# Edge runs joined block by block, and deformable gathers written out, in a four-stage metaformer kernel

## What was changed

Three things are changed.

First, runs are joined inside `edge_states`. VectorE now works out, before the final scans of a block, each run's last group by itself: `closing` (0 for edges of the run's last target, else a very negative number; made at the end of the sort) masks the others, an exponential and one more product of messages give the sums, two transposes on TensorE bring maxima and sums of 128 runs into 20 partitions, two scans over them with a value carried over from the block before (`run_m`, `run_v`) join them, and a transpose back gives each run the maximum and the sums that it starts with (`carry`). Which runs go on is told by `opens` and `closes`, the first and last target of each run. The steps that VectorE counts in a block (`N_STEPS`) go from 19 to 52. `stitch_runs`, the tables `ends` and `carry`, the gather "gc" and its part of `edge_ends` and `graph_gates` are gone.

Second, ten blocks are fixed (eight with an image, two without), and the rest are done singly, all in buffer 0, with `single` as the semaphore that frees it. The count is the number of blocks that hold edges that count, less ten, at least 1.

Third, the gathers of `deform` are written out for all tiles, take their indices straight from `index`, and the copy to `ibuf` is gone.

```diff
+            sp.wait_ge(out_ready, 9)
+            sp.dma_start(ordered(d["closing"]), closing).then_inc(stored, 16)
...
+                dve.wait_ge(source_out, 16)
+                dve.wait_ge(out_ready, 6)
+                so(dve.tensor_tensor(by_run(closing), by_run(target), one(closes[:, :]).to_broadcast([128, R, RUN]),
+                                     ALU.is_equal))
+                dve.tensor_scalar(closing, closing, -1.0, BIG, ALU.add, ALU.mult).then_inc(out_ready, 1)
...
-            with pool.Fori(0, TILES // BUFS) as i:
-                for b in range(BUFS):
-                    t = BUFS * i + b
+            for t in range(TILES):
+                b = t % BUFS
+                if t >= BUFS:
                     pool.wait_ge(tap_mm, TAPS * (t + 1))
-                    pool.sem_inc(turns, 1)
-                    pool.tensor_copy(ibuf[:, b, :], index[:, bass.ds(t, 1), :]).then_inc(i_done, 1)
-                    pool.wait_ge(i_done, t + 1)
-                    pool.sem_inc(turns, 1)
-                    for k in range(TAPS):
-                        pool.indirect_dma_start(
-                            out=patches[:, b, k, :], out_offset=None, in_=table,
-                            in_offset=bass.IndirectOffsetOnAxis(ap=ibuf[:, b, k:k + 1], axis=0)).then_inc(in_[b], 16)
+                for k in range(TAPS):
+                    pool.indirect_dma_start(
+                        out=patches[:, b, k, :], out_offset=None, in_=table,
+                        in_offset=bass.IndirectOffsetOnAxis(ap=index[:, t, k:k + 1], axis=0)).then_inc(in_[b], 16)
...
-            st(dve.tensor_scalar(iblk[:, 0:1], iblk[:, 0:1], IMAGES // 2 + 1, None, ALU.max))
+            st(dve.tensor_scalar(iblk[:, 0:1], iblk[:, 0:1], -FIXED, 1, ALU.add, ALU.max))
...
+            def edges(s, b, free, n):
                 one = bass.ds(s, 1)
-                sp.wait_ge(used, s + 1)
+                sp.wait_ge(free, n)
...
+                sp.dma_start(closing[:, b:b + 1, :], blocks(d["closing"])[:, one, :]).then_inc(edge_in[b], 16)
                 sp.dma_start(A[:, b:b + 1, :, :], placed[:, one, :, :]).then_inc(edge_in[b], 16)
-
-            with sp.Fori(0, EARLY) as i:
+                for k, ids in enumerate((d["opens"], d["closes"][0:RUNS])):
+                    sp.dma_start(run_ids[:, b:b + 1, k:k + 1], of_run(ids)[:, one, :]).then_inc(edge_in[b], 16)
+                sp.wait_ge(ids_used, s + 1)
+                for k, ids in enumerate((d["opens"], d["closes"][0:RUNS], d["closes"][1:RUNS + 1])):
+                    sp.dma_start(row_ids[:, k:k + 1, :], ids.rearrange("(s p) -> s p", p=128)[one, :]
+                                 .rearrange("(a s) p -> a s p", a=1).to_broadcast([ROWS, 1, 128])).then_inc(ids_in, 16)
...
+            def join_runs(s):
+                pe.wait_ge(ends_done, 2 * s + 2)
+                nc.tensor.transpose(ps[0:ROWS, BANK_H, CHUNK:512], tops[:, :], core.ident[:, :])
+                nc.tensor.transpose(ps[0:ROWS, BANK_H + 1, CHUNK:512], vals[:, :], core.ident[:, :]).then_inc(ends_mm, 1)
+                pe.wait_ge(run_done, s + 1)
+                pe.sem_inc(turns, 1)
+                for k, x in enumerate((run_m, run_v)):
+                    tr = nc.tensor.transpose(ps[:, BANK_H, CHUNK + k * ROWS:CHUNK + (k + 1) * ROWS], x[:, 0:128],
+                                             core.ident[0:ROWS, 0:ROWS])
+                tr.then_inc(back_mm, 1)
+                pe.wait_ge(carried, s + 1)
...
+                for k, x in enumerate((w, drop[:, :, :], w, decay)):
+                    act.wait_ge(act_in, 4 * s + k + 1)
...
+            with pool.Fori(0, more(pool)) as j:
+                edges(0, FIXED // 2 + j, single, j + 1)
...
+                dve.wait_ge(edge_in[b], 80 * (use + 1))
+                st.mark(dve.tensor_scalar(reset[:, :], same[:, b, :], -1.0, BIG, ALU.add, ALU.mult))
+                st(dve.tensor_tensor(goes_on[:, :], run_ids[:, b, 0:1], run_ids[:, b, 1:2], ALU.is_equal))
+                st.mark(dve.tensor_copy(opening[:, 0:1], goes_on[:, :]))
+                st(dve.tensor_tensor_scan(out=opening[:, 1:], data0=same[:, b, 1:], data1=same[:, b, 1:],
...
+                dve.wait_ge(ids_in, 48 * (s + 1))
+                st.mark(dve.tensor_tensor(row_reset[:, :], row_ids[:, 0, :], row_ids[:, 1, :], ALU.is_equal))
+                st(dve.tensor_tensor(run_val[:, :], row_ids[:, 0, :], row_ids[:, 2, :], ALU.is_equal))
+                dve.sem_inc(ids_used, 1)
...
+                last = m[:, :, RUN:RUN + 1]
+                st(dve.tensor_scalar(minus[:, :].rearrange("p (h a) -> p h a", a=1), last, -1.0, None, ALU.mult))
+                for h in range(HEADS):
+                    ins = dve.scalar_tensor_tensor(out=w[:, h, :], in0=e[:, h, :], scalar=minus[:, h:h + 1],
+                                                   in1=closing[:, b, :], op0=ALU.add, op1=ALU.add)
+                    if h < HEADS - 1:
+                        st.mark(ins)
+                ins.then_inc(act_in, 1)
+                st.mark(dve.tensor_copy(tops[:, 0:HEADS].rearrange("p (h a) -> p h a", a=1), last))
+                st(dve.tensor_copy(tops[:, HEADS:].rearrange("p (h e) -> p h e", h=HEADS),
+                                   last.to_broadcast([128, HEADS, GE])))
+                dve.sem_inc(ends_done, 1)
...
+                dve.wait_ge(act_out, 4 * s + 1)
+                messages()
+                st.mark(dve.tensor_reduce(vals[:, 0:HEADS], w, AX.X, ALU.add))
+                st(dve.tensor_reduce(vals[:, HEADS:], msg, AX.X, ALU.add))
+                dve.sem_inc(ends_done, 1)
+
+                dve.wait_ge(ends_mm, s + 1)
+                run_top, run_sum = ps[0:ROWS, BANK_H, CHUNK:512], ps[0:ROWS, BANK_H + 1, CHUNK:512]
+                st(dve.tensor_tensor_scan(out=run_m[:, 1:], data0=row_reset[:, :], data1=run_top,
+                                          initial=run_m[:, 0:1], op0=ALU.add, op1=ALU.max))
+                st.mark(dve.tensor_tensor(drop[:, 0, :], run_top, run_m[:, 1:], ALU.subtract))
+                st(dve.tensor_tensor(drop[:, 1, :], run_m[:, 0:128], run_m[:, 1:], ALU.subtract))
+                dve.tensor_tensor(drop[:, 1, :], drop[:, 1, :], row_reset[:, :], ALU.min).then_inc(act_in, 1)
...
+                dve.wait_ge(act_out, 4 * s + 2)
+                st(dve.tensor_tensor(run_val[:, :], run_sum, drop[:, 0, :], ALU.mult))
+                dve.tensor_tensor_scan(out=run_v[:, 1:], data0=drop[:, 1, :], data1=run_val[:, :],
+                                       initial=run_v[:, 0:1], op0=ALU.mult, op1=ALU.add).then_inc(run_done, 1)
+                dve.wait_ge(back_mm, s + 1)
+                st(dve.tensor_copy(carry[:, :], ps[:, BANK_H, CHUNK:CHUNK + 2 * ROWS]))
+                dve.sem_inc(carried, 1)
+                dve.wait_ge(run_done, s + 1)
+                st.mark(dve.tensor_copy(run_m[:, 0:1], run_m[:, 128:129]))
+                st.mark(dve.tensor_copy(run_v[:, 0:1], run_v[:, 128:129]))
+
+                st.mark(dve.tensor_copy(m[:, :, 0:1], carry[:, 0:HEADS].rearrange("p (h a) -> p h a", a=1)))
+                for h in range(HEADS):
+                    st.mark(dve.scalar_tensor_tensor(out=now[:, h, :], in0=opening[:, :], scalar=carry[:, h:h + 1],
+                                                     in1=now[:, h, :], op0=ALU.add, op1=ALU.max))
+                st(dve.tensor_copy(reset[:, 0:1], opening[:, 0:1]))
...
+            for s in range(IMAGES, FIXED):
+                edges(s, s % 2, s // 2)
+                if s == FIXED - 2:
+                    dve.sem_inc(single, 1)
+            with dve.Fori(0, count) as j:
+                edges(FIXED + j, 0, FIXED // 2 + j)
+                dve.sem_inc(single, 1)
...
-            gather(core, "gc", t["carry"], 2 * (HEADS + HF), before, TILES, 8, keep(carried, "c"))
-            graph_gates(core, p, t, feats, tgt_score, has, repeats, at_run, carried, gates)
+            graph_gates(core, p, t, feats, tgt_score, has, repeats, at_run, gates)
```

More of the change, by code:

```diff
@@ L393, in attention_and_sort @@
     same = core.XN[:, IMG:IMG + WIDTH]
+    closing = source.bitcast(F32)
     zeros = core.XN[:, IMG + 2 * PIX:]
@@ L1921, in _ @@
                                          ).then_inc(y_stored[c % 2], 16)
-            count = pairs(sp)
-            with sp.Fori(EARLY, count) as i:
-                for b in range(2):
-                    edges(i, b)
+            for s in range(IMAGES, FIXED):
+                edges(s, s % 2, used, s + 1)
+            count = more(sp)
+            with sp.Fori(0, count) as j:
+                edges(FIXED + j, 0, single, j + 1)
             sp.wait_ge(w_in, 64)
@@ L1959, in _ @@
                             second_layer(i * 2 * CPI + k, k, e)
+                    join_runs(2 * i + b)
+            for s in range(IMAGES, FIXED):
+                join_runs(s)
+            with pe.Fori(0, more(pe)) as j:
+                join_runs(FIXED + j)
         @block.scalar
@@ L2051, in edges @@
```

(23 more changed lines are left out.)

314 lines of the change are left out of this document (114 added, 200 removed).

## The program it belongs to

```python
x = x + conv0(ln_c(x))            # attention over 48 x 48 pixels, 8 images, 128 channels
t = tokens(x); t = t + ffn0(ln_t(t))            # 8 experts, the best 2 of each token
x = x + conv1(ln_c(x))            # deformable 3 x 3 convolution, batch norm, relu
t = tokens(x); t = t + ffn1(ln_t(t), edge_index)        # graph attention gates 4 experts

# ffn1, M = 18432 tokens, edge_index (2, 524288) drawn from 0 to 32767
h = (x_flat @ W_gat).reshape(M, 4, 4)           # 4 heads, 4 values each
e = leaky_relu(a_src[src] + a_dst[dst], 0.2)
ee = exp(e - segment_max(e, dst)[dst])
alpha = ee / segment_sum(ee, dst)[dst]
agg = segment_sum(h[src] * alpha[:, :, None], dst)
# layer norm, the mean over heads, the best 2 of 4 as gates of 4 small experts
```

## The kernel as it stood

| | us |
|---|---|
| median of 3 runs | 8844.35 (8823.2 to 8848.36) |
| the profiled execution | 8841.99 |
| its span | 8840.2 |
| GpSimd busy | 3889.3 (44%) |
| TensorE busy | 5174.0 (59%) |
| VectorE busy | 3989.0 (45%) |
| attention and sort | about 295 to 2190 |
| deformable gathers | about 3695 to 5560 |
| edge blocks | about 6100 to 8138 |
| stitching, gathers, gates | about 8138 to 8699 |
| combination | about 8699 to 8840 |

### One profiled run, no edit

How to read it: one execution, slowest core, us unless ns; L and a number is a source line. 1 busy time by engine, 2 the same in 40 slices (tenths; PEclk the granted TensorE clock), 3 DMA queues, 4 the chain that set the end, 5 groups by cost and what they waited for, 6 DMA issues and landing times. The chain is left out here.

```text
span 8840.2 us, 91607 instructions
## 1 busy us (share of the span) xinstructions
PE 5174.0 (59%) x29327; PEld 3809.6 (43%) x29327; DVE 3989.0 (45%) x5261; ACT 2223.1 (25%) x4392; POOL 3889.3 (44%) x4067
## 2 busy tenths in 40 slices
PE   6888888870839987588888888533335332000005
PEld 4444444440624445488888888422224222000005
DVE  4888867778434443444554445520121121012108
ACT  0666666660213333211111111201112111000000
POOL 2000000000124431277777777136777777775560
PEclk7899999995769998799999999656667666555557
DMA  3000000000070016166666666171222222125015
GB/s 152 13 6 6 6 6 6 1 1 29 0 244 27 27 36 201 54 184 184 185 185 184 183 183 185 57 51 43 44 51 63 53 49 45 17 17 25 10 14 214
DMA packets 384952, 671.69 MB, mean 76 GB/s; under 512 B 124466, under 2 KB 247370, under 8 KB 376682
## 3 DMA queue, kind: packets, MB, share of 16 engines
q0 software_dynamic: 176320, 379.74, 18.5%
q1 hardware_dynamic: 203858, 261.44, 10.1%
q10 hardware_dynamic: 4608, 28.46, 0.8%
HBM read 518.73 MB, written 200.87 MB: 81 GB/s over the span
## 5 line engine op out<-in xcount | busy, mean ns | idle before, releaser
L2009 POOL DMA_INDIRECT XN<-graph_sources,es_ibuf x1536 | 1483.4, 966 | 509.8 <-issue 509.8
L1419 POOL DMA_INDIRECT XN<-corner_table,df_ibuf x1296 | 1348.6, 1041 | 467.6 <-issue 329.4
L1438 PE MATMUL psum<-XN 128*128 128x128 f32 x10368 | 1293.3, 287 | 348.5 <-DMA XN<-corner_table,df_ibuf 348.4
L1438 PEld LDWEIGHTS psum<-XN 128*128 128x128 f32 x10368 | 1255.0, 202 | 374.6 <-issue 374.6
L1477 DVE TENSOR_TENSOR XN<-ident,dp_corner_w 128x512 f32<-128x512 f32 x1296 | 913.5, 705 | 944.6 <-PE psum L1438 925.9
L1937 PE MATMUL psum<-es_x_in,es_w 128*128 128x384 f32 x768 | 301.7, 518 | 981.3 <-ACT es_hid L1972 659.8
L721 POOL TENSOR_TENSOR X<-X,at_att 128x384 f32<-128x384 f32 x48 | 117.8, 2455 | 1687.3 <-DVE at_att L890 1687.3
L613 PE MATMUL psum<-at_probs,at_hT 128*128 128x384 f32 x1728 | 702.7, 490 | 7.3 <-ACT at_probs L691 7.1
L1937 PEld LDWEIGHTS psum<-es_x_in,es_w 128*128 128x128 f32 x768 | 138.6, 201 | 1047.8 <-ACT es_hid L1972 669.2
L1463 ACT ACTIVATE XN<-psum 128x384 f32<-128x384 f32 x432 | 211.8, 490 | 1503.7 <-PE psum L1438 1503.7
L577 PE MATMUL psum<-at_stack 128*128 128x384 bf16 x1728 | 419.6, 393 | 280.9 <-ACT psum L675 205.5
(11 more groups left out here) (404 smaller groups left out, 8811.0 us busy)
## 6 DMA issues: line engine op xcount, KB each, us to landing
corner_table<-ln_rows SPq DMA_DIRECT2D x192, 192.0 KB, 2.8
expert_rows<-es_y SPq DMA_DIRECT2D x48, 768.0 KB, 3.7
XN<-expert_rows SPq DMA_DIRECT2D x48, 768.0 KB, 9.1
XN<-graph_sources,es_ibuf POOLq DMA_INDIRECT x1536
XN<-corner_table,df_ibuf POOLq DMA_INDIRECT x1296
graph_states<-XN ACTq DMA_DIRECT2D x12, 1536.0 KB, 5.4
X<-in_x SPq DMA_DIRECT2D x8, 1152.0 KB, 15.3
xn_first<-XN SPq DMA_DIRECT2D x12, 768.0 KB, 3.2
```

The lines of the kernel that those rows point to most:

```text
L1419: pool.indirect_dma_start(out=patches[:, b, k, :], out_offset=None, in_=table, in_offset=bass.IndirectOffsetOnAxis(ap=ibuf[:, b, k:k + 1], ...
L1438: mm = nc.tensor.matmul(ps[:, g, (k % 3) * TILE:(k % 3 + 1) * TILE], patches[:, b, k, c * D:(c + 1) * D], diag[:, k % RING, c, :], start=c ...
L2009: pool.indirect_dma_start(out=G[:, b, f, :], out_offset=None, in_=t["sources"], in_offset=bass.IndirectOffsetOnAxis(ap=ibuf[:, b, f:f + 1] ...
```

## A guess before measuring

GpSimd's indirect gathers were taken as the bound, with barrier-separated steps in the tail hiding nothing. Terms summed to -496 us: 8842.0 - 496 = 8346, on the median 8348 us; range 8305 to 8415.

## On the chip

Faster: a run takes 5.5% less time than it did.

The changed kernel takes 8348.88 us (median of 4 runs, 8346.86 to 8350.15), the kernel before 8839.21 us beside it (4 runs, 8823.2 to 8848.36). The ratio is 0.9447, with a 95% interval of 0.9431 to 0.9463: 5.5% faster. The prediction was 8348 us. It is right as a whole; several of its terms are not, and they cancel. The profiled execution has a span of 8348.0 us, 492.2 less than the 8840.2 of before.

What follows compares the result with a forecast made beforehand.

Steps and rivals of the forecast that it cites:

- end of the sort: Sort's end: `closing` needs a compare, a scaling and a store after that of `source`; +9 us (+7 to +16).
- deformable gathers: Deformable stage: writing gathers out saves 102 us of index copies, less 15 us of gaps; -87 us (-102 to -25).
- a block, contention, start, count: Edge stage: one block fewer -167 us, gathers stretched by VectorE's new work +16, first loads +2, reading the count +1.
- the gather of `carry`: Graph's tail: this list goes, from its first gather to the next stage's start on its queue; -187 us.
- The exposed tail: After the last edge block's rows: VectorE's added work, hidden in other blocks, shows once; +16 us (12 to 25).
- The copy and its wait: Deformable stage, each tile's end: index copy before the next gather goes, 0.71 us x 144 = 102 us saved.
- I take the nearest row, the written-out list, 9 x 1.6 = 15 us: Deformable stage: one long gap per 144 of 1296 straight-line gathers, costing 15 us, bounds 0 and 77.
- The product is now done twice, and the other passes add perhaps 0.4: 1.6 x 10: Edge blocks: VectorE's added work stretches GpSimd's gathers in ten blocks; +16 us (0 to +35).
- The rival (b): GpSimd held up more: contention, exposed tail and the sort's end at upper bounds; 8383 us, chance 0.07.
- A block is 7770.65 - 7603.77 = 166.9 us: Edge blocks: eleven instead of twelve, the saved block valued at the distance between two block starts; -167 us.
- Start and count: Edge stage: three more transfers ahead of GpSimd's first gather, +2 us (0 to +4); GpSimd reading its block count, +1.

## Looking back

### Why the prediction was right, and where it was not

The span is 492.2 us shorter, the sum was 496. By stages, from the traces (what each row compares is in the text above or in the groups named):

| part | predicted | measured |
|---|---|---|
| up to the end of the sort, unchanged | 0 | -6.4 |
| end of the sort | +9 | +7.8 |
| from there to the first deformable gather | 0 | -1.9 |
| deformable gathers | -87 | -74.8 |
| from there to the edge stage, unchanged | 0 | -8.3 |
| edge stage to the last rows: a block, contention, start, count | -148 | -140.5 |
| last rows to last store | +16 | +16.3 |
| `stitch_runs` | -87 | -86.8 |
| `edge_ends` | -2 | -2.5 |
| the gather of `carry` | -187 | -186.9 |
| gates | -10 | -9.2 |
| combination, hand-offs | 0 | +1.1 |

**Right, with the size.** What was removed whole was measured in the trace of before and behaved as measured: the block count (11), stitching, a list of 144 gathers, the gates' merge. The exposed tail came out at 35.0 us as forecast, from rows of like operations; the scans' 1.1 us that I had not reckoned with is within it. In the blocks with expert work, but for the first, VectorE is still idle for 60.4 to 63.3 us before its rows, where it was 77.1 to 77.9 and the forecast was 60. The runs with the longer chain confirm that this is the slack: 43 us were hidden, of 86 some 27 were not.

**The deformable list: the step was right, two terms were wrong.** The copy and its wait were worth the 102 us (99 in the total and 105 in the stage, without contention). Then, *"I take the nearest row, the written-out list, 9 x 1.6 = 15 us"* failed: the list of 1296 has no such gap, and every gather follows 0.30 us after the last. By the rule of the Trainium skill named there ("Runtime: NRT & Kernel Launch", Instruction fetch mechanics) these 15 us would be nought, and the trace agrees with it. The list of `ga` still has one gap (1.88 us), so the rows carried over from that list didn't hold for this one, and why one has it and the other not stays open. The length of a straight list isn't it: the gap stands before the 114th gather in that list, in the list of `carry` of the kernel before (2.08 us), and in each edge block too (3.2 us and more), though the blocks are a loop. The term that was missing altogether is the contention with VectorE: +27 us, 1376.0 - 1348.6 us of gathers. I counted VectorE's effect only where it gets *new* work. Here its work is unchanged, and what changed is how many gathers start beside it and how much each is stretched. By luck the missing 27 and the superfluous 15 leave only 12.

**Contention in the edge blocks: right mechanism, half the size.** *"The product is now done twice, and the other passes add perhaps 0.4: 1.6 x 10"*: measured are 3.3 us a block on average, 33 us over the ten blocks that have VectorE's work beside them, just under the upper bound given (35 us). The gathers of such a block are 4.8 us together above 0.95 each, where it was 1.5. Mis-sized was the product: the four gathers of the two products, 1.51, 1.80, 1.67 and 1.94 us, are 3.1 us together above 0.95, where the one product of before cost 1.2, so 1.9 more and not 1.2; beside the scans stand 0.9 us that I had put at nothing, and the other passes leave some 0.5, about the 0.4 put there. The rival (b) had this part, but not the others. The inference of the Trainium skill ("SBUF — State Buffer", Who interferes with whom) that would have made this term near nought was wrong here; what it says of tensor_reduce held (46 us of reductions a block added 0.1 us to its gathers).

**The block that went.** *"A block is 7770.65 - 7603.77 = 166.9 us"* took the wrong block for the one that goes. It is the last one, and from its first gather to its last that was 172.8 us, where the others take 164.8 to 167.2; the longest gap, 8.83 us, lies in it. -173 and +33 are the -140 of the table; the forecast had -167 and +16.

**Start and count.** Neither +2 nor +1 is to be seen: from SP's first transfer to the first gather 9.4 us against 9.6 before.

**What covered the rest.** Unchanged stretches gave 16.6 us, which the forecast had at nought. Of these, the 6.4 up to the end of the sort are scatter, since the changed kernel's profile is the earliest of all there. Without the 16.6 us the kernel would have been at 8365, still in the range: that the forecast was met to a microsecond is luck, a sum of errors with opposite signs.

### What to carry to other kernels

Where GpSimd's indirect gathers are the bound, read their mean length: above the undisturbed value (here 947 ns), look for a VectorE instruction beside them with two operands in SBUF, and put one of the two in PSUM; it took one copy ahead of the loop and one changed operand, and gave 141 us. When a pause is taken out of a list, reckon with contention growing, here by 27 of the 102 us, even though the work that disturbs it is unchanged. A chain that is hidden behind a transfer costs nothing up to the slack read in the trace and its full excess in every round beyond, and between two blocks in one set of buffers there was none at all.

### What the runs showed of the hardware beyond that

**One operand decides.** A product of 128x512 with both operands in SBUF takes 704 ns and stretches gathers from 947 to 1062 ns on average; with one in PSUM it takes 692 ns and stretches none. A scan with two operands in SBUF leaves them at 0.96 us; with a third operand per partition it takes 7.7 instead of 6.5 us for twenty, and stretches the gathers to 1.2.

**Unchanged code can run at another pace.** The 48 statistics instructions behind the deformable stage are the same in all kernels. Groups by line on VectorE from 5200 to 5800 us, first the kernel before, then the one with the deformable list alone:

```profile
L1515 DVE BATCH_NORM_STATS2 bn_stats<-X x48 | 26.9, 560 | 13.9 <-issue 7.8 <-PEq L88 6.1
```

```profile
L1511 DVE BATCH_NORM_STATS2 bn_stats<-X x48 | 26.9, 560 | 13.9 <-issue 7.8 <-PEq L88 6.1
```

and then the changed kernel:

```profile
L1527 DVE BATCH_NORM_STATS2 bn_stats<-X x48 | 23.6, 560 | 5.8 <-DVEq L88 5.8
```

In the first two, 0.16 us stand between two of them; in the changed kernel and the eleven kernels made from it they overlap, and the group is done in 23.6 us instead of 34.7. These 11.0 us are more than the whole 8.3 us in the table; the rest of that stretch is 2.7 us longer. The deformable list is not its cause, since it is on either side of the divide; which of the other parts is, whether through the place of the instructions in the program or otherwise, stays open.
